# Up-projection norm's scale and offset applied in ScalarE's copy, preparation and late order rearranged, filling products in two steps

**Profile.** One profiled execution on the slowest core, in us unless ns is written; L12 is line 12 of the kernel. 1 busy time (PEld: TensorE's weight loads), 2 busy tenths in 40 slices (PEclk: granted clock), 3 DMA queues, 4 the chain that ended last, 5 costly groups with the idle time before them and its releaser, 6 DMA issues.

```text
span 633.4 us, 12729 instructions
## 1 busy us (share of the span) xinstructions
PE 567.7 (90%) x4394; PEld 426.0 (67%) x4394; DVE 508.4 (80%) x1773; ACT 291.6 (46%) x750; POOL 280.6 (44%) x651
## 2 busy tenths in 40 slices
PE   2776697789999999999999999999999999998866
PEld 1535446376878687777777777868686868675755
DVE  6796367878989898989898989888898989976433
ACT  3110313346464646465546464545555554545522
POOL 4864202672535444444535353535353535252521
PEclk9996557999999999999999999999999999999988
DMA  7873030303030303040303030312111120000000
GB/s 180 323 258 142 0 114 2 115 2 107 18 108 8 118 2 124 2 124 2 124 1 119 6 97 29 84 42 71 54 56 70 34 91 10 1 10 2 9 1 17
DMA packets 16836, 42.38 MB, mean 67 GB/s; under 512 B 2722, under 2 KB 9458, under 8 KB 16260
## 3 DMA queue, kind: packets, MB, share of 16 engines
q1 hardware_dynamic: 16772, 41.57, 20.4%
HBM read 39.40 MB, written 2.16 MB: 66 GB/s over the span
## 4 chain that ended last, share of the span: by engine, by line
PE 67%; DVE 9%; issue 4%; ACT 2%; POOL 2%; POOLq 0%; DVEq 0%
PE BB L1104 9%; PE D L1104 9%; PE BB L1127 8%; PE SS L1092 4%; PE SS L1093 4%; PE D L1121 4%; DVE ang L809 3%; PE PC L1227 2%; PE PC L1229 2%; PE PC L1262 2%; PE BB L1187 2%; PE BB L1188 2%; PE BB L1221 2%; PE BB L1222 2%; PE SS L1079 2%
## 5 line engine op out<-in xcount | busy, mean ns | idle before, releaser
L521 POOL TENSOR_SCALAR var_in<-mv 128x1 f32<-128x1 f32 x64 | 13.9, 218 | 254.6 <-DVE mv L741 145.2
L776 DVE MATCH_REPLACE8 work<-top,work 128x257 f32<-128x257 f32 x192 | 77.3, 410 | 0.0
L1104 PE MATMUL D<-ang,e_w 128*128 128x128 f32 x512 | 72.3, 288 | 0.0
L1104 PEld LDWEIGHTS D<-ang,e_w 128*128 128x128 f32 x512 | 64.3, 198 | 10.1 <-issue 10.1
L770 DVE MAX8 top<-work 128x8 f32<-128x257 f32 x192 | 71.0, 411 | 0.0
L1121 PE MATMUL D<-expw,ang 128*128 128x256 f32 x256 | 64.7, 383 | 1.2 <-ACT ang L594 0.9
L1104 PE MATMUL BB<-ang,w 128*128 128x128 f32 x512 | 63.0, 283 | 0.9 <-ACT ang L589 0.9
L1104 PEld LDWEIGHTS BB<-ang,w 128*128 128x128 f32 x512 | 60.0, 196 | 4.0 <-issue 2.6
L1127 PE MATMUL BB<-expw,ang 128*128 128x256 f32 x256 | 57.9, 379 | 0.0
L615 ACT ACTIVATE expo<-SS,nmax,srs 128x257 f32<-128x257 f32 x64 | 32.7, 562 | 53.9 <-DVE work L756 53.7
L1121 PEld LDWEIGHTS D<-expw,ang 128*128 128x128 f32 x256 | 46.8, 190 | 9.5 <-DVE ang L809 1.9
(11 more groups left out here) (261 smaller groups left out, 1273.0 us busy)
## 6 DMA issues: line engine op xcount, KB each, us to landing
ctx_n<-in_ctx_n SPq DMA_DIRECT2D x16, 768.0 KB
ctx_t<-in_ctxT SPq DMA_DIRECT2D x16, 514.0 KB
ctx_t<-in_ctxT SPq DMA_DIRECT2D x16, 257.0 KB
xT<-in_xT SPq DMA_DIRECT2D x16, 128.0 KB, 2.3
x_all<-in_x SPq DMA_DIRECT2D x4, 512.0 KB, 12.7
out<-out_sb SPq DMA_DIRECT2D x16, 128.0 KB, 1.7
ctx_l<-in_ctx_l SPq DMA_DIRECT2D x16, 96.0 KB
w<-in_W SPq DMA_DIRECT2D x1, 1024.0 KB
```

The source lines that it names most:

```text
L776: V.match_replace(work[:, 2 * q + k, :], top[:, 2 * q + k, 8 * r8:8 * r8 + 8], work[:, 2 * q + k, :], TAKEN).then_inc(chains["taken"], 1)
L1104: ins = MM(bank[:, 128 * m:128 * m + 128], w[:, k, at:at + 128], xs[:, 128 * k:128 * k + 128], start=k == 0, stop=k == 1)
```

**Timings so far.**

| | before |
|---|---|
| time, median of 3 | 629.05 us (628.9 to 631.32) |
| the profiled execution, its time | 635.15 us |
| its span | 633.4 us |
| PE busy | 567.7 us (90%) |
| DVE busy | 508.4 us (80%) |
| ACT busy | 291.6 us (46%) |
| POOL busy | 280.6 us (44%) |
| mean granted clock of TensorE | 0.951 |

**Reference program.**

```python
# block 1 on x_text = layernorm(x), x_vision = ctx (257 x 192)
Q, K = x_text @ Wq, x_vision @ Wk                       # 4 heads of 32
scores = einsum(Q, K) / sqrt(32)
topv, topi = top_k(scores, 32);  probs = softmax(topv)  # scattered back
attn_mean = attn.mean(heads);  c_t = (attn_mean @ (x_vision @ Wv)) * text_mask
x = layernorm(x_text) * g_norm_in + b_norm_in
scale_in, shift_in = split(c_t @ W_film_in + b_film_in)
x = x * (1 + mod_gate * scale_in) + mod_gate * shift_in
y = s4d(x, log_dt, A, C, D_skip)                        # convolution with a kernel of 32 lags
scale_out, shift_out = split(c_t @ W_film_out + b_film_out)
xt = x_text + y * (1 + mod_gate * scale_out) + mod_gate * shift_out
h = layernorm(xt) * g_ffn + b_ffn
xt = xt + gelu(h @ W1 + b1) @ W2 + b2                   # 256 -> 1024 -> 256
x1 = x + layernorm(xt) * g_norm_out + b_norm_out
# block 2: x2 = x1 + attention over the 32 tokens of each sequence, with wq, wk, wv, wo
# block 3: logits = cos(x, centroids) + x @ w_route; the two best of 8 experts, softmax, sum
out = x2 + sum_e gate_e * (gelu(x @ w1_e + b1_e) @ w2_e + b2_e)
```

**Patch.**

- The up-projection's norm: g_ffn and b_ffn are applied by ScalarE as scale and bias of the two copies that bring hT out of PSUM. The scaling of W1 and the product of b_ffn with W1 leave the preparation.
- The film weights: ScalarE copies them out with the gate's factor, the biases come in as a further row of the product, and GpSimd applies g_norm_in and b_norm_in. Centroids and the text mask go from VectorE to GpSimd, the centroids into step 1. All four groups of lag products are VectorE's. The masks and loads come in another order, and context loads have semaphores of their own.
- The keyed products of tile 1 and the scores of tile 0 stand at other places of the preparation; the kernel's transform (kf) moves into step 1.
- Late in every step: hn ahead of a match replacement on VectorE, hT ahead of o2 and the first half of the up-projection ahead of the keyed products on TensorE, Gelu's table load ahead of r and the first Gelus ahead of the keyed copies on ScalarE, and xt_b later on GpSimd.
- Steps 1 and 2 have six dense products each (128x128 with 128x512) into a bank that no one reads.

```diff
+            pool.wait_ge(s["ld_vm"], 16)
+            link(nc.gpsimd.tensor_copy(valid, vm8[:, :]))
+            ts(vm[:, :], valid, MASKED, -MASKED, ALU.mult, ALU.add).then_inc(s["setup_v"], 1)
...
-            pool.wait_ge(s["pw_g"], 1)
-            pool.wait_ge(s["ld_film"], LD_FILM)
-            pool.wait_ge(s["ld_k"], LD_K)
-            r = slice(64, 65)
-            ts(film2[r, 2 * D:3 * D], brow[r, 2 * D:3 * D], mgate[r, :], 1.0, ALU.mult, ALU.add)
-            ts(film2[r, 3 * D:4 * D], brow[r, 3 * D:4 * D], mgate[r, :], None, ALU.mult)
-            ts(brow2[r, D:2 * D], brow[r, D:2 * D], mgate[r, :], None, ALU.mult)
-            link(ts(brow2[r, 0:D], brow[r, 0:D], mgate[r, :], 1.0, ALU.mult, ALU.add))
-            tt(film2[r, 0:D], brow2[r, 0:D], gin[r, :], ALU.mult)
-            link(tt(brow2[r, 2 * D:3 * D], brow2[r, 0:D], bin_[r, :], ALU.mult))
-            tt(film2[r, D:2 * D], brow2[r, D:2 * D], brow2[r, 2 * D:3 * D], ALU.add).then_inc(s["film_g"], 1)
-
-            pool.wait_ge(s["film_g"], 1)
-            pool.wait_ge(s["uu_v"], 1)
-            tt(ang[:, 24:32, :], expw[:, 0:8, :], uu[:, 3, :].rearrange("p (o b) -> p o b", o=1).broadcast_to([128, 8, D]), ALU.mult).then_inc(s["prod_g"], 1)
-
-            pool.wait_ge(s["cent_ss"], 1)
-            link(ts(cent_s[:, :], cent_s[:, :], TINY, None, ALU.max))
-            root_wide(cent_s[:, :], cent_r[:, :], nw_h[0:NE, 0:1], nw_t[0:NE, 0:1], NE).then_inc(s["cent_rs"], 1)
-
             norm_inputs(Tile(0))
+
+            pool.wait_ge(s["ld_cent"], LD_CENT)
+            pool.wait_ge(s["ld_any"], 16)
+            link(nc.gpsimd.tensor_copy(text_m[:, :], tm8[:, :]))
+            link(ts(text_m[:, :], text_m[:, :], 1.0 / H, None, ALU.mult))
+            link(tt(text_m[:, :], text_m[:, :], anyb[:, :], ALU.mult))
+
+            def film_inputs():
+
+                pool.wait_ge(s["film_a"], 1)
+                pool.wait_ge(s["ld_rows"], LD_ROWS)
+                pool.wait_ge(s["setup_prod"], 4)
+                for f, n in ((film1, 128), (film2, 65)):
+                    link(tt(film_t[0:n, :], f[0:n, 0:D], bin_[0:n, :], ALU.mult))
+                    link(tt(f[0:n, D:2 * D], f[0:n, D:2 * D], film_t[0:n, :], ALU.add))
+                    ins = tt(f[0:n, 0:D], f[0:n, 0:D], gin[0:n, :], ALU.mult)
+                    if n == 128:
+                        link(ins)
+                ins.then_inc(s["film_g"], 1)
+
+            def centroids():
+
+                pool.wait_ge(s["cent_ss"], 1)
+                link(ts(cent_s[:, :], cent_s[:, :], TINY, None, ALU.max))
+                link(root_wide(cent_s[:, :], cent_r[:, :], nw_h[0:NE, 0:1], nw_t[0:NE, 0:1], NE))
+                link(ts(cent_r[:, :], cent_r[:, :], 1e12, None, ALU.min))
+                ts(cent[:, :], cent[:, :], cent_r[:, :], None, ALU.mult).then_inc(s["cent_n"], 1)
+
+            film_inputs()
...
-                    nc.gpsimd.tensor_tensor(xt_b[:, :], xt[:, :], b2[:, :], ALU.add).then_inc(s["xtb_g"], 1)
                 if c:
                     norm(3, c)
                     length(c)
                 if a:
                     weights(a, 0)
+                if a and a.n == 1:
+                    centroids()
+                if b:
+                    nc.gpsimd.tensor_tensor(xt_b[:, :], xt[:, :], b2[:, :], ALU.add).then_inc(s["xtb_g"], 1)
...
+                if a and a.n == 1:
+                    act.wait_ge(s["kf_mm"], 1)
+                    copy(kern_f[:, :], D1[0:NF, 0:D], "kf_sb")
...
+                if b:
+                    A(ahead[:, :], b1[:, 0:1], ACT.Gelu)
                 if c:
                     wait(act, s["r_mm"], one(c))
                     A(r_c[:, :, :, :].rearrange("p j b t -> p b j t"), C0[:, D:2 * D].rearrange("p (b j t) -> p b j t", b=BT, j=2), ACT.Copy).then_inc(s["r_a"], 1)
                 if b:
-                    A(ahead[:, :], b1[:, 0:1], ACT.Gelu)
                     wait(act, s["hT_mm"], one(b))
-                    copy(hT[:, :], B0[:, 0:D], "hT_a")
+                    for k in range(2):
+                        ins = A(hT[:, 128 * k:128 * k + 128], B0[:, 128 * k:128 * k + 128], ACT.Identity, bias=bffn[:, k:k + 1], scale=gffn[:, k:k + 1])
+                    ins.then_inc(s["hT_a"], 1)
+                if b:
+                    gelus(act1, 0, B1, b1, "w1a_mm", "ga_a", b)
                 if following:
                     keyed(following)
                 if b:
-                    gelus(act1, 0, B1, b1, "w1a_mm", "ga_a", b)
                     gelus(act1, 1, B0, b1, "w1b_mm", "gb_a", b)
...
+            A(film1[:, 0:2 * D], B0[:, :], ACT.Copy, scale=mgate)
             A(film1[:, 2 * D:4 * D], B1[:, :], ACT.Copy, scale=mgate)
-            A(film2[0:64, 2 * D:4 * D], D1[0:64, :], ACT.Copy, scale=mgate[0:64, :]).then_inc(s["film_a"], 1)
+            for k, bank in enumerate((D0, D1)):
+                A(film2[:, 2 * D * k:2 * D * k + D], bank[0:65, 0:D], ACT.Identity, bias=row64[0:65, :], scale=mgate[0:65, :])
+                ins = A(film2[:, 2 * D * k + D:2 * D * k + 2 * D], bank[0:65, D:2 * D], ACT.Copy, scale=mgate[0:65, :])
+            ins.then_inc(s["film_a"], 1)
             act.wait_ge(s["qkw_mm"], 1)
             A(qk_w[:, :, :].rearrange("p a b -> p (a b)"), C0[:, :], ACT.Copy, scale=0.25).then_inc(s["qkw_sb"], 1)
             query(Tile(1))
-            act.wait_ge(s["cent_t"], 1)
-            A(route[:, :, NE:2 * NE], S[1][:, 0:2 * NE].rearrange("p (a b) -> p a b", a=2), ACT.Copy).then_inc(s["route_a"], 1)
-            act.wait_ge(s["b1_mm"], 1)
-            for k in range(2):
-                ins = A(w1[:, k, :], w1[:, k, :], ACT.Copy, scale=gffn[:, k:k + 1])
-            ins.then_inc(s["w1_a"], 1)
+            keyed(Tile(1))
             act.wait_ge(s["kt_mm"], 1)
-            copy(kern_t[:, :, :], PC[:, :, 0:D], "kt_sb")
-            act.wait_ge(s["kf_mm"], 1)
-            copy(kern_f[:, :], D1[0:NF, 0:D], "kf_sb")
-            keyed(Tile(1))
+            copy(kern_t[:, :, :], BB[:, :, 0:D], "kt_sb")
             run(step)
...
+                    if b.n == 0:
+                        dve.wait_ge(s["kf_sb"], 1)
                     kern_two = kern_f[:, :].rearrange("p (o b) -> p o b", o=1).broadcast_to([NF, 2, D])
                     V.tensor_tensor(had[0:NF, 0:2, :], BB[0:NF, :, 0:D], kern_two, ALU.mult)
                     V.tensor_tensor(had[0:NF, 2:4, :], PC[0:NF, :, D:2 * D], kern_two, ALU.mult).then_inc(s["had_v"], 1)
                 if a and a.n == 1:
+                    V.scalar_tensor_tensor(cent2, cent[:, :], 1.0, cent[:, :], ALU.mult, ALU.mult, accum_out=cent_s[:, :]).then_inc(s["cent_ss"], 1)
...
-                if a:
-                    take8(a, 0, 3)
                 if b:
                     wait(dve, s["rs0_g"], one(b))
                     V.tensor_scalar(hn[:, :], xt[:, :], mv[0][:, 0:1], rstd[0][:, 0:1], ALU.subtract, ALU.mult).then_inc(s["hn_v"], 1)
+                if a:
+                    take8(a, 0, 3)
                 if c:
...
-            dve.sem_inc(s["uu_v"], 1)
-            products(1)
-            products(2)
-
-            dve.wait_ge(s["ld_cent"], LD_CENT)
-            link(V.tensor_tensor(cent2[:, :], cent[:, :], cent[:, :], ALU.mult))
-            V.reduce_sum(cent_s[:, :], cent2[:, :], AXX).then_inc(s["cent_ss"], 1)
-            dve.wait_ge(s["ld_any"], 16)
-            link(V.tensor_copy(text_m[:, :], tm8[:, :]))
-            V.scalar_tensor_tensor(text_m[:, :], text_m[:, :], 1.0 / H, anyb[:, :], ALU.mult, ALU.mult).then_inc(s["tm_ready"], 1)
+            for k in range(1, 4):
+                products(k)
 
             take8(first, 0, 2)
             find8(first, 0, 3)
             take8(first, 0, 3)
             probs(first, 0)
-
-            dve.wait_ge(s["film_mm"], 1)
-            dve.wait_ge(s["ld_film"], LD_FILM)
-            dve.wait_ge(s["ld_k"], LD_K)
-            for rows, f_in, dst in ((slice(0, 128), B0, film1), (slice(0, 64), D0, film2)):
-                V.scalar_tensor_tensor(dst[rows, 0:D], f_in[rows, 0:D], mgate[rows, :], gin[rows, :], ALU.mult, ALU.mult)
-                link(V.scalar_tensor_tensor(film_t[rows, :], f_in[rows, 0:D], mgate[rows, :], bin_[rows, :], ALU.mult, ALU.mult))
-                link(V.scalar_tensor_tensor(dst[rows, D:2 * D], f_in[rows, D:2 * D], mgate[rows, :], film_t[rows, :], ALU.mult, ALU.add))
-            dve.sem_inc(s["film_sb"], 1)
-
-            dve.wait_ge(s["cent_rs"], 1)
-            link(V.tensor_scalar(cent_r[:, :], cent_r[:, :], 1e12, None, ALU.min))
-            V.tensor_scalar(cent[:, :], cent[:, :], cent_r[:, :], None, ALU.mult).then_inc(s["cent_n"], 1)
             top8(first, 1, 1)
             top8(first, 1, 2)
-            dve.wait_ge(s["b1_mm"], 1)
-            V.tensor_tensor(b1[:, :], S[0][:, 0:HID // 128], b1raw, ALU.add).then_inc(s["b1_v"], 1)
+            dve.wait_ge(s["ld_k"], LD_K)
+            dve.wait_ge(s["ld_rows"], LD_ROWS)
             run(step)
...
+                filling = a and a.n in (1, 2)
+
```

(142 more changed lines are left out.)

42 lines of the change are left out of this document (17 added, 25 removed).

**After the run.** Change in run time: -3.1%.

| | before | after |
|---|---|---|
| time, median | 629.26 us (628.9 to 631.32) | 610.15 us (608.03 to 612.09) |
| ratio | | 0.9689, 95% interval 0.9641 to 0.9738 |
| span of the profiled execution | 633.4 us | 606.2 us |
| mean granted clock in it | 0.951 | 0.985 |

Where those 6 us lie is not known, so stretches read from the trace of the kernel before may be too long, by 6 us in all. The four runs of the changed kernel lie in two pairs, 608.0 and 608.3 us at a mean granted clock of 0.985, and 612.0 and 612.1 us at 0.978; its trace is one of the first pair.

What follows compares the result with a forecast made beforehand. TensorE was taken to bound steps from the third on, and before that mutual waits of VectorE and TensorE and a clock at 0.50. The terms summed as 18 + 4 + 3 - 3 = 22 us, so 607 us, range 599 to 616.

Steps and rivals of the forecast that it cites:

- 18 us for the start of step 1, 4 us for its clock: Preparation and step 1: shorter waits save about 18 us; step 1's late products, no longer at half clock, perhaps 4 more.
- Lag products: 6.9 us for three groups against 8.8 for two beside GpSimd: Preparation, VectorE: three lag products alone take 6.9 us, two beside GpSimd 8.8; 1.9 us go, within the 18.
- Full clock in step 1 through the change: Step 1: its late products no longer run at half clock, perhaps 4 us saved.
- Fillings: 2 us in step 2, nothing in step 1: Steps 1 and 2: six filling products each; in step 1 they fall into idle time, in step 2 cost 2 us.
- 3 us in the steady steps, because the keyed products no longer wait: Steady steps: keyed products' wait for the second residual, 3.8 us in 13 steps, goes as the up-projection runs first; 3 counted.
- 1 us for GpSimd's film work: Preparation: GpSimd's longer share of the film work costs 1 us.
- The way to a slower kernel, half clock through step 2: Step 2: clock stays at 1.2 GHz, some 26 us of products take twice as long, ending near 633 us; slower 0.03.

Runs made afterwards that it cites:

- the last two kernels without fillings: Kernel before plus norm in ScalarE's copy, late order and all lag products on VectorE: 616.87 us; and the changed kernel without its twelve filling products: 606.28 us.

**Why the prediction was right, and where its steps missed.**

Main cause: the preparation and step 1 got shorter. TensorE reached the first down-projection after 85.0 us instead of 105.9, 20.9 us earlier, and the whole kernel's median fell by 19.1 us. The trace of the kernel before is of an execution 6 us above its median; even if all of that lay ahead of the first down-projection, some 15 us of the 20.9 would be left. With the norm's scale and offset moved into ScalarE's copy as the only edit, the kernel took 620.6 us instead of 628.7, and the first down-projection came 11 us earlier; the rest of the new preparation (all lag products on VectorE, centroids, film weights and masks off VectorE's path, other places of the scores and keyed products) brought it from 95.6 to 83.6 us without fillings, and the median from 622.7 to 606.3.

In bold is what the prediction counted on, behind it what the runs showed.

- **18 us for the start of step 1, 4 us for its clock.** Right in sum: the average of tile 0's attention started at 57.0 us instead of 74.1 (17.1), and from there to the first down-projection it took 27.9 us instead of 31.8 (3.8). The parts were not as forecast. The gain in step 1 was not in its late products: ahead of the transposes of the normalised tile it took 19.5 us instead of 24.5, behind them 8.5 instead of 7.3, as these still began at 1.2 GHz. VectorE was done with tile 0's probabilities at 49.4 us instead of 64.9, 15.5 us earlier and not 11, since its work also began earlier (the last lag products at 33.6 instead of 37.9). And most of its idle time ahead of step 1's first maximum did not go: 5.2 us of 7.6 stayed, as TensorE, which now ran all its lag products in one stretch (48.1 to 53.4 us), got to the scores only then.
- **Lag products: 6.9 us for three groups against 8.8 for two beside GpSimd.** Right: 6.8. With this as the only further edit, the first down-projection came 2.1 us earlier. The traces show how: beside GpSimd the first group, begun 0.05 us ahead of GpSimd's, took 2.29 us; GpSimd's ended 6.7 us after that start; the second group took 6.62 us and ended 2.2 us after GpSimd's, as if each waited for the other. The Trainium skill, "SBUF — State Buffer", section "Who interferes with whom", has a VectorE instruction with two inputs in SBUF contend with a GpSimd instruction that reads SBUF, and lets the order of issue decide which of the two blocks; the trace agrees, 8.83 us for two groups beside GpSimd's against 6.70 for three without it.
- **Full clock in step 1 through the change.** Right up to the wait for the normalised tile, and not because of the fillings. In the kernel before, TensorE had no product at all between 50 and 55 us, and the granted clock stood at 0.50, the 1.2 GHz level, for most of the time from there to 104 us. In the changed kernel that hole is filled with its own work, and the clock was at 1.00, 2.4 GHz, from 55 to 70 us with and without fillings. With the norm's edit alone the hole stayed whole, and the clock was at 0.50 from 60 to 75 us. The Trainium skill, "TensorE: Matmul & The Clock Gate", section "What's actually happening", says that recent activity sets the clock; the trace agrees as to the order of things, idle first and then the lower clock.
- **Fillings: 2 us in step 2, nothing in step 1.** In step 2 the mechanism, products on the path, was right, the size somewhat small: it took 30.5 us without any filling and 33.2 with them, 2.6 us. In step 1 the step failed: not all of its fillings fell into idle time: the first stands on the path ahead of the average of tile 0's attention, which started 1.3 us earlier without them, and the first down-projection came 1.4 us earlier. That is 4.0 us together, and the median was 606.3 instead of 610.15 us (the intervals of the two ratios overlap). They did not save the products behind the wait for the normalised tile: the first half of the up-projection took 3.78 us with them and without, 2.05 at full clock.
- **3 us in the steady steps, because the keyed products no longer wait.** The wait went, but the forecast left out two things. In the traces a steady step fell from 32.55 to 31.96 us, 6.5 us in eleven, as the wait for the transposed probabilities went too. Part of that may belong to the one profiled execution of the kernel before: with the norm's copies alone, which do not touch that wait, a steady step already took 32.17 us. The late order gave the last 0.21 us, 2.3 in eleven steps, which is near the 3 us. What it costs in the other steps was put at nothing: added to the norm's copies it lost 1.8 us in step 2, 0.7 in the last steps and 0.8 on the way to the first down-projection, and moved the median from 620.6 to 622.7. In a step that is not full, TensorE comes to the transposes before VectorE has the normalised tile (1.05 us of waiting in step 2), which the products of o2 had covered, and behind that wait the clock was at 0.50 for some 3 us; this made some 1.4 of the 1.8 us.
- **1 us for GpSimd's film work.** Not seen: the film weights were ready at 50.6 us, ahead of TensorE's first product with them at 56 us.
- **607 us, 599 to 616.** 610.15 us: in the range, with terms that missed in opposite directions, so that the sum is closer than its parts, in part by luck. The way to a slower kernel, half clock through step 2, did not happen: the clock there was at 1.00 from 85 us on, with and without fillings. In four kernels near this one (fillings in step 1 only, GpSimd's sum put back, and the late order without the new preparation, twice) it fell to 0.50 for some 3 us of step 2, which cost 1.3 to 1.7 us.

What stays open: which of the remaining moves of the preparation is worth how much of the 10.6 us between the last two kernels without fillings. They were run together only. Open too is what made the clock fall in step 2 of some kernels and not of others, and where the 6 us lie by which the traced execution of the kernel before was longer than its median.

**What to carry to other kernels.**

A preparation that several engines share is bound by the waits between them, and a hole in TensorE's work there is paid twice: once as waiting and again at half clock in what follows. Moving a scale and an offset from the weights into a copy that has to be made anyway took 7 us of narrow products off that path for two copies instead of one. Closing the hole with the kernel's own work made filling products needless here, and the kernel was 4 us faster without them; and an order that suits the full steps is to be priced in the first and last steps too, where the work that used to cover a wait is missing and the clock can fall behind the wait. A trace is one execution: before its stretches are compared, its time is to be held against the median.

**What the runs showed of the hardware.**

A start that differs by a hundredth of a microsecond decides what a GpSimd sum does to VectorE: in the kernel before, where it began 46 to 58 ns after the scaling of the probabilities (128x32), this took 0.81 to 0.82 us instead of 0.24; in the changed kernel with the sum at its old place it began 64 to 70 ns after it, the scaling was untouched, and VectorE's product after the next transposition took 0.45 us instead of 0.29. In one step of that kernel it began at 54 ns, and the scaling took 0.82 us again. So waits that come from two engines side by side can appear in every step of one trace and be missing from that of a kernel whose edit has nothing to do with them, as here with the norm alone.

The tail shows what the clock does to the same instructions: in two kernels whose tails are alike it took 43.3 us at a mean granted clock of 0.87 and 39.9 us at 0.95.
